# Graph attention layer on eight cores: ScalarE marks the second adjacency tile, VectorE interleaves products with the searches, SP reads the fallback flag ahead of the last store

## The chip, the cores and the metric

The kernel runs on the 8 cores of one Trainium2 chip, and each core computes 512 of the 4096 rows. The metric is the device time in microseconds (us) of the slowest core. Each engine (PE, the matrix engine; DVE, the vector engine; ACT, the scalar engine; POOL, GpSimd; SP, which issues DMAs) runs its own instruction stream in program order, and the engines wait for each other on semaphores. All streams are written by hand.

## What is computed

The reference is one graph transformer layer with 8 heads of 16 columns. Cut to what matters:

```python
qkv = layer_norm(x, g1, be1) @ w_qkv               # x: 4096 x 128
scores = einsum('nhd,mhd->hnm', q, k) * SCALE
scores = where(adj != 0, scores, -inf)             # adj: 4096 x 4096, sparse
out = einsum('hnm,mhd->nhd', softmax(scores), v)
x = x + out @ w_proj + b_proj
return x + gelu(layer_norm(x, g2, be2) @ w1 + b1) @ w2 + b2
```

A row has few neighbours, except for the first 13 rows of each core (the heavy ones).

## The kernel before, in words

Each core projects all 4096 tokens to keys and values, writes them to a table in DRAM, finds the neighbours of its own rows in the adjacency matrix, gathers their keys and values by index, and does the attention over these slots. The 512 own rows are four light tiles of 128 rows, A, B, C and E (s = 0 to 3); the heavy rows are spread over the 128 partitions of a fifth tile, H.

- **Table.** SP loads the tokens in groups; PE turns them (`turn`) and projects them (`project`), ACT scales the result out of PSUM (`keep`), DVE makes the statistics (`statistics`), SP stores keys and values. Groups 8 to 10 are the tokens of tile H, which POOL has gathered; their keys stay in SBUF.
- **Marks and codes.** The adjacency of a light tile comes in two halves of 1 MB (`load_adjacency`), through two buffers in turn. A half is made 0/1 by `mark(s, half)`: in the kernel before on DVE for tiles 0 and 1, on ACT for tiles 2 and 3. SP issues a half of tile 3 only when the same half of tile 1 is marked. DVE's `leave_out_own(s)` takes out the diagonal. Then PE sums the marks, weighted, into PSUM (`codes(s)`, two banks, matmuls of lines 717 to 731).
- **Search.** DVE's `search(s)` takes the 8 largest codes of each part with MAX8 (line 1248), splits them, and writes the indices of the slots. `codes(s+1)` waits until the MAX8s of `search(s)` have read the one pair of banks.
- **Gather.** POOL gathers one slot of all 128 rows per indirect DMA (line 607), 35 in all and in order: slots 12 to 18 and 18 to 26 after the table is stored and A is searched, 26 to 34 and 34 to 36 after B, 38 to 40 after C, 40 to 47 and 47 to 49 after E. Neighbouring tiles share slots.
- **Attention over slots.** For each piece of a tile DVE multiplies keys and queries (line 1326) and reduces over a head's columns (line 1331): `products`. Then it adds the mask, takes the maximum (`slot_scores`) and subtracts it (`subtract_max`); ACT makes the exponentials (`slot_exp`); DVE weighs the values (`weigh_values`, line 1374); PE sums over the slots (`sum_slots`, line 747); DVE divides (`finish_attention`). For tile H the maximum goes through PE twice (`share_heavy_max`), and the sums of H and A go into one PSUM region, H first.
- **Tail.** In two pairs of tiles (A and B, then C and E): turn, project, second layer norm (`tail_statistics`, `tail_norm`), feed forward with a GELU on ACT, store. ACT loads another function table before the GELU and again after it.
- **Fallback.** The searches also note whether some row had too many neighbours; the sum over the rows is a flag in SBUF (`dense_needed`, made by `reduce_flags` on DVE and a matmul). At its end every engine reads the flag and branches over a dense version, which doesn't run with these inputs.

The order around the change is that of DVE's stream (the last part of the listing), of PE's and ACT's streams, and of SP's end. In the kernel before each `products` call does the multiplication and right behind it its reduction, and `slot_scores` and `subtract_max` take one tile.

## Time and profile before

| | |
|---|---|
| three runs, median (all) | 144.71 us (143.86, 144.71, 151.99) |
| profiled execution, its own time | 145.22 us |
| its span on the slowest core (core 3) | 141.9 us |
| busy, share of the span: PE, DVE, ACT, POOL | 64%, 57%, 38%, 47% |
| chain that ended last, by engine | PE 46%, DVE 18%, DMA 13%, issue 11%, ACT 4% |

The span runs from the first to the last instruction of the core, so 3.3 us of the profiled time lie around it. All times in the rows are from the span's start on core 3, unless another core is named. The busy shares are averages over stages with different limits: the table (to about 40 us), the search (to about 85 us) and the attention with the tail (from there).

### The profile page before, as it was taken

Reading aid. Unit: us, or ns where it says so; the run is one execution under the profiler, and the core shown is the slowest. Engines: PE = TensorE matmul, PEld = TensorE weight load, DVE = VectorE, ACT = ScalarE, POOL = GpSimd, SP = SyncE. Lnnn points to the kernel's source line nnn. Section 1 sums busy time; section 2 is a strip of 40 time slices with the busy share of each in tenths; the row PEclk is TensorE's granted clock in tenths of the full one; section 3 lists DMA queues with packets and bytes.
Section 4 is the critical chain, followed back from the end, with each engine's and each line's share of the span. In section 5 each row is a group of like instructions: output and inputs, shape, how many; then the busy total and the mean of one; then the engine's idle time right before and its main releaser. Section 6 shows DMA issues by size and latency. Waiting matters only on the chain.

```text
span 141.9 us, 1543 instructions; the slowest of 8 cores (129.3 to 141.9 us)
## 1 busy us (share of the span) xinstructions
PE 90.3 (64%) x418; PEld 64.5 (45%) x418; DVE 81.6 (57%) x261; ACT 53.6 (38%) x116; POOL 66.7 (47%) x101
## 2 busy tenths in 40 slices
PE   6889964599896006602918608911998735996880
PEld 2357853485675002100303108801998514895570
DVE  4988997000870319697187189999971996003310
ACT  7669944785490003976500000010000226601640
POOL 6977788700006878788778208788900000000000
PEclk9999999559999955555555775775589995599999
DMA  4989996334259999999113200001100000000101
GB/s 109 203 294 323 316 348 229 150 150 187 111 173 261 243 289 314 321 348 313 39 32 89 64 0 23 19 6 45 34 0 0 0 0 5 0 0 0 37 2 51
DMA packets 8510, 18.21 MB, mean 128 GB/s; under 512 B 2203, under 2 KB 4887, under 8 KB 7474
## 3 DMA queue, kind: packets, MB, share of 16 engines
q1 hardware_dynamic: 6498, 16.07, 35.1%
q0 software_dynamic: 2000, 2.00, 5.7%
q8 instruction: 5, 0.08, 0.2%
q14 instruction: 7, 0.06, 0.2%
HBM read 16.85 MB, written 4.46 MB: 150 GB/s over the span
## 4 chain that ended last, share of the span: by engine, by line
PE 46%; DVE 18%; DMA 13%; issue 11%; ACT 4%; another core or an unknown queue 3%; SPq 2%; DVEq 0%; ACTq 0%
PE ps_kv L703 13%; PE ps_kv L747 11%; DMA adj_sb<-in_own_adj 9%; PE ps_c L720 6%; DMA x_sb<-in_table 4%; DVE s_raw L1331 3%; PE ps_t L690 3%; PE ps_c L717 2%; PE ps_kv L804 2%; PE ps_c L804 2%; DVE stage L1326 2%; PE ps_kv L811 1%; PE ps_t L811 1%; ACT stage L989 1%
## 5 line engine op out<-in xcount | busy, mean ns | idle before, releaser
L607 POOL DMA_INDIRECT kv<-keys_values,index x35 | 41.2, 1178 | 31.0 <-DMA keys_values<-stage 15.6
L703 PE MATMUL ps_kv<-w_centred,x_t 128*128 128x256 f32 (+1 forms) x86 | 24.1, 429 | 5.6 <-ACT x_t L974 4.5
L703 PEld LDWEIGHTS ps_kv<-w_centred,x_t 128*128 128x128 f32 x86 | 17.2, 210 | 9.5 <-ACT x_t L974 5.0
L1248 DVE MAX8 cand<-ps_c 128x8 int32<-128x128 f32 (+1 forms) x14 | 5.9, 460 | 20.2 <-PE ps_c L731 13.8
L717 PE MATMUL ps_c<-position,ones_half 1*128 1x512 f16 x8 | 4.3, 540 | 17.2 <-DVE nonzero L1169 9.4
L989 ACT ACTIVATE stage<-ps_kv,rstd 128x256 f32<-128x256 f32 x28 | 11.2, 469 | 5.8 <-PE ps_kv L703 5.3
L601 POOL DMA_INDIRECT x_raw<-in_table,index x10 | 11.3, 1129 | 3.6 <-issue 2.7
L747 PE MATMUL ps_kv<-stage,light_ident 128*128 128x136 f32 x46 | 8.0, 352 | 6.3 <-DVE stage L1374 6.3
L747 PEld LDWEIGHTS ps_kv<-stage,light_ident 128*128 128x128 f32 x46 | 7.8, 257 | 6.5 <-DVE stage L1374 6.5
L1169 DVE TENSOR_SCALAR nonzero<-adj_sb 128x2048 bf16<-128x2048 int32 x4 | 4.9, 1236 | 9.9 <-DMA adj_sb<-in_own_adj 9.9
L717 PEld LDWEIGHTS ps_c<-position,ones_half 1*128 1x128 f16 x8 | 0.8, 97 | 19.9 <-issue 10.2
L1007 ACT ACTIVATE nonzero<-adj_sb 128x2048 bf16<-128x2048 uint32 x4 | 7.7, 1914 | 2.9 <-issue 1.7
L720 PE MATMUL ps_c<-nonzero,fold_weights 128*128 128x512 bf16 x18 | 8.8, 624 | 0.0
L747 PE MATMUL ps_kv<-prod_h,heavy_rows 128*128 128x136 f32 x22 | 5.0, 418 | 5.5 <-DVE prod_h L1374 5.5
L996 ACT ACTIVATE log_var<-mean_var,eps_col 128x4 f32<-128x4 f32 (+1 forms) x11 | 3.4, 312 | 13.0 <-DVE mean_var L1294 13.0
L1382 DVE RECIPROCAL inv_sum<-ps_kv 128x16 f32<-128x16 f32 x2 | 0.5, 258 | 12.7 <-PE ps_kv L747 12.7
L747 PEld LDWEIGHTS ps_kv<-prod_h,heavy_rows 128*128 128x128 f32 x22 | 4.8, 319 | 6.3 <-DVE prod_h L1374 6.3
L1019 ACT COPY attn_t<-ps_t 128x256 f32<-128x256 f32 x2 | 0.7, 372 | 18.2 <-PE ps_t L760 18.2
L974 ACT COPY x_t<-ps_t 128x512 f32<-128x512 f32 (+1 forms) x11 | 6.3, 574 | 3.2 <-PE ps_t L690 1.7
L1290 DVE BATCH_NORM_STATS2 stat<-x_sb 128x6 f32<-128x128 f32 x32 | 6.8, 274 | 0.4 <-DMA x_sb<-in_table 0.4
L1012 ACT ACTIVATE stage<-s_msk 128x184 f32<-128x184 f32 x1 | 0.4, 357 | 17.4 <-DVE s_msk L1353 17.4
L989 ACT ACTIVATE kv<-ps_kv,rstd 128x256 f32<-128x256 f32 x15 | 6.4, 479 | 0.1
(208 smaller groups left out, 191.9 us busy)
## 6 DMA issues: line engine op xcount, KB each, us to landing
adj_sb<-in_own_adj SPq DMA_DIRECT2D x8, 1024.0 KB, 7.5
keys_values<-stage SPq DMA_DIRECT2D x7, 512.0 KB, 2.8
x_sb<-in_table SPq DMA_DIRECT2D x8, 256.0 KB, 6.2
kv<-keys_values,index POOLq DMA_INDIRECT x35, 3.3
keys_values<-kv SPq DMA_DIRECT2D x4, 128.0 KB
w_sb<-in_w SPq DMA_DIRECT2D x2, 256.0 KB
adj_sb<-in_heavy_adj SPq DMA_DIRECT2D x1, 256.0 KB, 2.9
out<-x SPq DMA_DIRECT2D x2, 128.0 KB, 2.1
```

The source lines that it names most:

```text
L601: pool.indirect_dma_start(x_raw[:, j, :], None, table, bass.IndirectOffsetOnAxis(ap=index[:, j:j + 1], axis=0), bounds_check=TABLE_ROWS - ...
L607: pool.indirect_dma_start(kv[:, j, :], None, kv_dram, bass.IndirectOffsetOnAxis(ap=index[:, j:j + 1], axis=0), bounds_check=N - 1, oob_is_ ...
L703: mm = nc.tensor.matmul(bank[:, cols[0]:cols[1]], x_t[q % 2][:, at:at + P], weights, start=True, stop=True)
L717: nc.tensor.matmul(ps_c[:, cols], ones_half[:], position[:, cols], start=True, stop=False)
L720: nc.tensor.matmul(ps_c[:, cols], weights[:, k, :], marks[:, first:first + BANK], start=False, stop=False)
L747: mm = nc.tensor.matmul(ps_sum(pair)[:, row, :], weights[:], prod[t][:, j, :], start=(first and j == 0), stop=(last and j == TILES[t].all ...
L804: nc.tensor.matmul(ps_f[f], w1_sb[:, f * P:(f + 1) * P], h2_t[:], start=True, stop=True).then_inc(e_ff1_ready, 1)
L974: nc.scalar.copy(x_t[q % 2][:, cols], ps_t[q % 2][:, cols]).then_inc(turned_kept, 1)
L989: ins = nc.scalar.activation(kept_keys_values(i), bank[:, at:at + 2 * D], ACT.Identity, scale=rstd[:, i:i + 1])
L1007: nc.scalar.activation(nonzero[s % 2][:, cols], adj_sb[s % 2][:, cols].bitcast(U32), ACT.Sign).then_inc(marked[s], 1)
L1248: nc.vector.max(cand[:, 8 * c:8 * c + 8], codes).then_inc(cands_found, 1)
L1290: ins = nc.vector.bn_stats(stat6[:, i, :], tokens(i))
```

## The change

There are three edits.

1. ACT marks tile 1 too, behind its last `keep`, and does H's exponentials between the marks of tiles 1 and 2. DVE loses the two marks; the statistics of the token groups 9 and 10 move ahead of `search(0)`.
2. DVE's order between the searches is new. H's products and maximum come between `search(0)` and `search(1)`, A's three pieces each before a search, H's values are weighed between `search(1)` and `search(2)`. PE's order follows: the maximum of H ahead of `codes(1)`, and the sums of H between `codes(1)` and `codes(2)`. Behind the searches `products`, `slot_scores` and `subtract_max` take several pieces or tiles and go through them step by step, and C's and E's pieces move forward.
3. SP reads the flag between the two stores, and the wait for the stores moves behind the branch.

```diff
-            for i in range(PAIRS):
-                store(i, i)
-            wait_stores(PAIRS)
+            store(0, 0)
             sp.wait_ge(flag_made, 1)
-            with sp.If(sp.value_load(dense_needed[0:1, 0:1], min_val=0, max_val=P) > 0):
+            dense_rows = sp.value_load(dense_needed[0:1, 0:1], min_val=0, max_val=P)
+            store(1, 1)
+            with sp.If(dense_rows > 0):
+                wait_stores(PAIRS)
...
                 wait_stores(2 * PAIRS)
+            wait_stores(PAIRS)
...
-            codes(1)
             pe.wait_ge(sums_made, 5)
             pe.wait_ge(kv_kept, len(BANKS_FILLED))
+            share_heavy_max()
+            codes(1)
+            sum_slots(H, heavy_rows, last=False)
             codes(2)
-            share_heavy_max()
             codes(3)
-            sum_slots(H, heavy_rows, last=False)
...
+            mark(1, 0)
+            mark(1, 1)
+            slot_exp(H)
             mark(2, 0)
             mark(2, 1)
             mark(3, 0)
             mark(3, 1)
-            slot_exp(H)
...
-            def products(t, n):
+            def products(*pieces):
...
+                for t, n in pieces:
...
+                    nc.vector.tensor_tensor(into, kv[:, first:last, 0:D],
...
+                for t, n in pieces:
...
+                    nc.vector.tensor_reduce(
...
-            search(0)
-            mark(1, 0)
-            mark(1, 1)
-            leave_out_own(1)
             statistics(9)
             statistics(10)
             note_own_edges()
             add_query_bias(LIGHT, 3)
-            search(1)
+            search(0)
             add_query_bias([H], banks_of(8)[0])
-            products(H, 0)
-            leave_out_own(2)
+            products((H, 0))
             slot_scores(H)
-            search(2)
             share_heavy_max()
+            leave_out_own(1)
             subtract_max(H)
-            leave_out_own(3)
             for q in range(TABLE_GROUPS):
                 dve.wait_ge(kv_stored[q], 64 if q == 0 else 16)
-            products(A, 0)
+            products((A, 0))
+            search(1)
+            weigh_values(H)
+            leave_out_own(2)
+            products((A, 1))
+            search(2)
+            leave_out_own(3)
+            products((A, 2))
             search(3)
-            weigh_values(H)
             reduce_flags()
-            products(A, 1)
-            products(A, 2)
-            slot_scores(A)
-            subtract_max(A)
-            products(B, 0)
-            products(B, 1)
-            slot_scores(B)
-            subtract_max(B)
+            products((B, 0), (B, 1))
+            slot_scores(A, B)
+            subtract_max(A, B)
+            products((C, 0))
             weigh_values(A)
             weigh_values(B)
...
-            products(C, 0)
-            products(C, 1)
+            products((C, 1), (E, 0))
             finish_attention(0)
-            products(E, 0)
+            products((E, 1))
+            slot_scores(C, E)
+            subtract_max(C, E)
             tail_statistics(0)
-            products(E, 1)
-            slot_scores(C)
-            subtract_max(C)
+            weigh_values(C)
             tail_norm(0)
-            slot_scores(E)
-            subtract_max(E)
-            weigh_values(C)
             weigh_values(E)
```

How the instructions stand on the engines, at three places. In these rows `stage` and `x_sb` are buffers that the products of A, and of B and C, reuse; the line numbers of the kernel after are 3 to 13 higher.

On DVE, before, behind the last instruction of `search(3)`:

```order
L1283 TENSOR_TENSOR worst<-found 128x7
L1374 TENSOR_TENSOR prod_h<-kv,prod_h 128x5x128
L1374 TENSOR_TENSOR prod_h<-kv,prod_h 128x6x128
L1427 TENSOR_REDUCE worst_of_row<-worst 128x1
L1429 TENSOR_SCALAR too_many<-worst_of_row 128x1
L1326 TENSOR_TENSOR stage<-kv,queries 128x8x128
L1331 TENSOR_REDUCE s_raw<-stage 128x64
L1326 TENSOR_TENSOR stage<-kv,queries 128x8x128
L1331 TENSOR_REDUCE s_raw<-stage 128x64
L1340 TENSOR_TENSOR s_msk<-s_raw,slot_bias 128x184
L1343 TENSOR_REDUCE s_max<-s_msk 128x8
L1353 TENSOR_TENSOR s_msk<-s_msk,s_max 128x184
```

The same place on DVE after the change:

```order
L1288 TENSOR_TENSOR worst<-found 128x7
L1440 TENSOR_REDUCE worst_of_row<-worst 128x1
L1442 TENSOR_SCALAR too_many<-worst_of_row 128x1
L1333 TENSOR_TENSOR x_sb<-kv,queries 128x8x128
L1333 TENSOR_TENSOR x_sb<-kv,queries 128x3x128
L1341 TENSOR_REDUCE s_raw<-x_sb 128x64
L1341 TENSOR_REDUCE s_raw<-x_sb 128x24
L1351 TENSOR_TENSOR s_msk<-s_raw,slot_bias 128x184
L1351 TENSOR_TENSOR s_msk<-s_raw,slot_bias 128x88
L1355 TENSOR_REDUCE s_max<-s_msk 128x8 x2
L1365 TENSOR_TENSOR s_msk<-s_msk,s_max 128x184
L1365 TENSOR_TENSOR s_msk<-s_msk,s_max 128x88
```

The weighing of H (`prod_h`) and two pieces of A (`stage`) have moved ahead of the last search; A's and B's scores now go in pairs.

On PE, before, from the end of `codes(1)` to the maximum of H:

```order
L731 MATMUL ps_c<-nonzero,fold_weights 128x512
L717 MATMUL ps_c<-position,ones_half 128x512
L720 MATMUL ps_c<-nonzero,fold_weights 128x512 x3
L724 MATMUL ps_c<-nonzero,fold_weights 128x256
L726 MATMUL ps_c<-nonzero,fold_weights 128x128
L728 MATMUL ps_c<-others,fold_weights 128x128
L717 MATMUL ps_c<-position,ones_half 128x512
L720 MATMUL ps_c<-nonzero,fold_weights 128x512 x3
L731 MATMUL ps_c<-nonzero,fold_weights 128x512
L737 MATMUL ps_kv<-ident,s_max 8x128
L739 MATMUL ps_kv<-ident,heavy_max_wide 128x8
```

The same place on PE after the change:

```order
L734 MATMUL ps_c<-nonzero,fold_weights 128x512
L750 MATMUL ps_kv<-prod_h,heavy_rows 128x136 x11
L720 MATMUL ps_c<-position,ones_half 128x512
L723 MATMUL ps_c<-nonzero,fold_weights 128x512 x3
L727 MATMUL ps_c<-nonzero,fold_weights 128x256
L729 MATMUL ps_c<-nonzero,fold_weights 128x128
L731 MATMUL ps_c<-others,fold_weights 128x128
L720 MATMUL ps_c<-position,ones_half 128x512
L723 MATMUL ps_c<-nonzero,fold_weights 128x512 x3
L734 MATMUL ps_c<-nonzero,fold_weights 128x512
```

The eleven sums of H now stand between the two sets of codes, and the two small matmuls of H's maximum have gone from behind `codes(2)` to the place ahead of `codes(1)`.

On DVE, before, around the division that ends the attention of A and B:

```order
L1331 TENSOR_REDUCE s_raw<-x_sb 128x56
L1382 RECIPROCAL inv_sum<-ps_kv 128x16
L1387 TENSOR_TENSOR attn<-ps_kv,inv_sum 128x256
L1326 TENSOR_TENSOR prod_e<-kv,queries 128x7x128
L1331 TENSOR_REDUCE s_raw<-prod_e 128x56
L1398 BN_STATS e_stat<-ps_t 128x6 x2
L1402 BN_AGGR e_mean_var<-e_stat 128x2 x2
L1407 COPY x_0<-ps_t 128x256
```

The same place on DVE after the change:

```order
L1333 TENSOR_TENSOR x_sb<-kv,queries 128x7x128
L1333 TENSOR_TENSOR prod_e<-kv,queries 128x7x128
L1341 TENSOR_REDUCE s_raw<-x_sb 128x56
L1341 TENSOR_REDUCE s_raw<-prod_e 128x56
L1395 RECIPROCAL inv_sum<-ps_kv 128x16
L1400 TENSOR_TENSOR attn<-ps_kv,inv_sum 128x256
L1333 TENSOR_TENSOR prod_e<-kv,queries 128x3x128
```

E's larger piece (`prod_e`, 7 slots) has moved from behind the division to the place ahead of it.

## Rows read from the trace of the kernel before

**Rows 1.** Cores: span and mean granted TensorE clock of two cores.

```profile
core 3: 141.9 us, clock 0.782
...
core 7: 129.3 us, clock 0.801
```

**Rows 2.** The chain that ended last, one piece: start us, us, what.

```profile
98.99 10.56 PE ps_kv L747 x68
```

**Rows 3.** Timeline of DVE, 52 to 103 us: start, us, instruction, [idle before <-releaser].

```profile
52.83 1.23 DVE L1169 TENSOR_SCALAR nonzero<-adj_sb 128x2048 bf16<-128x2048 int32 x1 [4.68 <-DMA adj_sb<-in_own_adj]
...
62.73 1.63 DVE L1326 TENSOR_TENSOR prod_h<-kv,queries 128x1408 f32<-128x1408 f32 x1
...
71.19 0.70 DVE L1248 MAX8 cand<-ps_c 128x8 int32<-128x512 f32 x1 [1.65 <-PE ps_c L731]
...
81.83 0.70 DVE L1248 MAX8 cand<-ps_c 128x8 int32<-128x512 f32 x1 [3.04 <-remote]
...
84.97 1.69 DVE L1374 TENSOR_TENSOR prod_h<-kv,prod_h 128x640 f32<-128x640 f32 x2
...
86.85 1.21 DVE L1326 TENSOR_TENSOR stage<-kv,queries 128x1024 f32<-128x1024 f32 x1
...
91.75 0.37 DVE L1340 TENSOR_TENSOR s_msk<-s_raw,slot_bias 128x184 f32<-128x184 f32 x1
...
97.32 3.29 DVE L1374 TENSOR_TENSOR stage<-kv,stage 128x1408 f32<-128x1408 f32 x2
...
102.29 0.53 DVE L1326 TENSOR_TENSOR x_sb<-kv,queries 128x384 f32<-128x384 f32 x1
```

**Rows 4.** Timeline of ACT, 55 to 118 us.

```profile
55.55 0.30 ACT L996 ACTIVATE log_var<-mean_var,eps_col 128x4 f32<-128x4 f32 x1 [13.03 <-DVE mean_var L1294]
...
59.58 1.93 ACT L1007 ACTIVATE nonzero<-adj_sb 128x2048 bf16<-128x2048 uint32 x1
...
68.26 1.91 ACT L1007 ACTIVATE nonzero<-adj_sb 128x2048 bf16<-128x2048 uint32 x1 [0.81 <-issue]
...
116.92 1.28 ACT L1086 ACT_TABLE_LOAD   x1
```

**Rows 5.** Timeline of PE, 66 to 119 us.

```profile
66.40 0.58 PE L717 MATMUL ps_c<-position,ones_half 1*128 1x512 f16 x1 [7.23 <-issue]
...
70.52 0.63 PE L731 MATMUL ps_c<-nonzero,fold_weights 128*128 128x512 bf16 x1
...
79.77 0.52 PE L731 MATMUL ps_c<-nonzero,fold_weights 128*128 128x512 bf16 x1
...
85.84 4.97 PE L747 MATMUL ps_kv<-prod_h,heavy_rows 128*128 128x136 f32 x22 [5.55 <-DVE prod_h L1374]
...
118.83 2.07 PE L804 MATMUL ps_kv<-h_t,w_sb 128*128 128x256 f32 x4 [2.50 <-ACT h_t L1032]
```

**Rows 6.** Timeline of POOL: the 15th, 22nd, 27th and 35th gather.

```profile
62.91 2.32 POOL L607 DMA_INDIRECT kv<-keys_values,index  x1 [0.35 <-issue]
...
73.11 0.99 POOL L607 DMA_INDIRECT kv<-keys_values,index  x1 [0.27 <-issue]
...
85.53 1.12 POOL L607 DMA_INDIRECT kv<-keys_values,index  x1 [6.36 <-DVE index L1214]
...
97.91 1.89 POOL L607 DMA_INDIRECT kv<-keys_values,index  x1 [0.27 <-issue]
```

**Rows 7.** Line 607 alone: all 35 gathers, nanoseconds, and their landing.

```profile
L607 POOL DMA_INDIRECT kv<-keys_values,index x35: 994/999/2316, 43.2 to 97.9; - x35
...
DMA to landing us min/median/max: 2.8/3.3/3.8
```

**Rows 8.** Windows of 1 us: us, PE busy, PEld, DVE, ACT, POOL, PEclk, DMA share, GB/s.

```profile
90.00:91.00 1.00, 1.00 (x9) 0.83 (x8) 0.97 (x2) 0.00 (x0) 0.73 (x2) 0.86 0.07 14
118.00:119.00 1.00, 0.17 (x1) 0.17 (x2) 1.00 (x3) 0.77 (x2) 0.00 (x0) 0.50 0.00 0
```

**Rows 9.** The end of SP's queue: its last store, and its wait for it.

```profile
138.32 0.39 SPq L518 DMA_DIRECT2D out<-x  x1
...
SPq L527 <- DMA out<-x: 2.0, 1, 2.0
```

More of the change, by code:

```diff
@@ L1335, in slot_scores @@
-            def slot_scores(t):
-                r = TILES[t]
+            def products(*pieces):
+                made = {}
+                for t, n in pieces:
+                    r, (first, last) = TILES[t], PIECES[t][n]
+                    if t == H:
+                        dve.wait_ge(kv_kept, len(BANKS_FILLED))
+                        dve.wait_ge(queries_made, 2)
+                    else:
+                        for g, (a, b) in enumerate(GATHERS):
+                            if a < last and first < b:
+                                dve.wait_ge(kv_in[g], 16 * (b - a))
+                    into = prod[t][:, r.inside((first, last)), 0:D]
+                    nc.vector.tensor_tensor(into, kv[:, first:last, 0:D],
+                                            queries[:, t, :].unsqueeze(1).broadcast_to([P, last - first, D]), ALU.mult
+                                            ).then_inc(prod_made, 1)
+                    products_made[0] += 1
+                    made[t, n] = products_made[0]
+                for t, n in pieces:
+                    r, (first, last) = TILES[t], PIECES[t][n]
+                    dve.wait_ge(prod_made, made[t, n])
+                    nc.vector.tensor_reduce(
+                        s_raw[t][:, r.inside((first, last)), :],
+                        prod[t][:, r.inside((first, last)), 0:D].rearrange("p s (h d) -> p s h d", d=HD), AX.X, ALU.add
+                        ).then_inc(s_raw_made, 1)
@@ new lines, in slot_scores, with subtract_max @@
+                for t in tiles:
+                    dve.wait_ge(s_msk_made, t + 1)
+                    nc.vector.tensor_reduce(s_max[:, t, :], s_msk[t][:].rearrange("p s h -> p h s"), AX.X, ALU.max
+                                            ).then_inc(s_max_made, 1)
+            def subtract_max(*tiles):
+                for t in tiles:
+                    dve.wait_ge(s_max_made, t + 1)
+                    row_maximum = s_max[:, t, :]
+                    if t == H:
+                        dve.wait_ge(heavy_max_ready, 1)
+                        row_maximum = ps_max[:, 0:HEADS]
+                    nc.vector.tensor_tensor(s_msk[t][:], s_msk[t][:],
+                                            row_maximum.unsqueeze(1).broadcast_to([P, TILES[t].all, HEADS]),
+                                            ALU.subtract).then_inc(s_sub_made, 1)
```

37 lines of the change are left out of this document (5 added, 32 removed).

## The prediction

> **What bounds the kernel now.** I read the cores first: core 3 is the slowest with 141.9 us, and it sets the time; core 7 is done after 129.3 [rows 1]. Then the chain that ended last and the timelines of the engines on core 3. Four things are to be seen.
>
> First, the search waits for data: DVE marks the second half of tile 1 at 52.83, and its idle time before ended with that DMA [rows 3]. Nothing in the change makes this arrive earlier.
>
> Second, from there to 84.97, when the last search is done, DVE mostly waits for PE's codes: 1.65 us before the MAX8 at 71.19 and 3.04 before that at 81.83 [rows 3]. In the same stretch there is work on DVE that doesn't need the searches that are still to come.
>
> Third, this work then stands behind the last search: the weighing of H at 84.97, two pieces of A from 86.85, A's scores from 91.75, B's, and the weighing of A only at 97.32 [rows 3]. PE's sums of A and B wait for that and take 10.56 us from 98.99 as one piece of the chain [rows 2]; the sums are done at 109.55.
>
> Fourth, behind the last output row the core still needs time: SP issues its last store from 138.32 to 138.71, waits 2.0 for it [rows 9], and the span ends at 141.9.
>
> **The change, part by part.** The sum is made on the profiled execution: 145.2, its span 141.9 and 3.3 around it. The median of the three runs is 144.7, so I take off 0.5 at the end.
>
> *Marks on ACT: the codes of tile 1 come 0.7 later.* A half costs DVE 1.23 [rows 3], ACT 1.91 [rows 4]. ACT has to be free: it sat idle for 13.03 until DVE made the statistics of group 9 at 55.55, and from there to its first mark at 59.58 it needed 4.0 [rows 4]. These statistics now come ahead of the first search, so ACT starts 13 earlier and is free at about 46.6, 6 ahead of the arrival. H's products (1.63 and a reduction like it [rows 3]) and its maximum fit between 46.6 and 52.83. So `codes(1)` starts at about 55.1 and, since a set of codes takes 4.75 (66.40 to 70.52 + 0.63 [rows 5]), ends at 59.9. Tile 3's loads wait for these marks, 0.7 later, behind tile 2's transfers, which cover that; without that cover it costs 0.7. On core 7 the data come earlier, and ACT will be late there; it has 12.6 to spare [rows 1].
>
> *Sums of H between the codes.* A search ends 3.1 behind its second MAX8 (81.83 to 84.97 [rows 3]), so `search(1)` ends at 63.0. H's first half is weighed by 63.9 (half of 1.69 [rows 3]), and PE adds H up in 4.97 [rows 5], to 68.9. Now `codes(2)` waits for that. At the low clock, 1.2 GHz, it would end at 73.6. In the trace of before, PE started the same sums at 85.84 [rows 5], and in the microsecond from 90 the granted clock was 0.86 on average [rows 8], so 2.4 GHz came some 4.4 after the start. If it does so again, `codes(2)` runs in half the time and ends at 71.4. I take 72.0, the nearer to the row.
>
> *Last search.* `search(2)` ends at 75.2, `codes(3)` follows with 4.75 at the low clock and ends at 80.0. A's third piece is now ahead of `search(3)` and needs the 22nd gather. That was issued at 73.11 [rows 6] and lands up to 3.3 later [rows 7]; the 15th, at 62.91, started as its index came, so these gathers shift by the same 0.7: landing at 77.1. Product and reduction (1.21 each [rows 3]) end at 79.6, the second MAX8 is at 80.3, the search is done at 83.5. Before, DVE got its second bank at 81.83 although PE's last matmul of it was over at 80.29 by the profile (79.77 + 0.52 [rows 5]); the profile calls the releaser remote, and I don't know what these 1.5 us are. With them, and all codes at the low clock, the end is 86.3. I take 84.2: **-0.8**, bounds -1.5 and +1.3.
>
> *Work that moved away from behind the last search.* From 84.97 to the weighing of A at 97.32 are 12.35. Out of this go H's weighing and A's two pieces, 91.75 - 84.97 = 6.78 less some 0.3 for the two flag instructions that stay. C's first piece comes in, a product and a reduction of 0.53 each [rows 3]. Pairs save the short waits between dependent instructions, an estimated 0.3. That leaves 6.6: **-5.75**, the main term. DVE starts to weigh A at 90.8; PE starts at 92.4 and needs the same 10.56, since it is as idle before as it was, to 103.0.
>
> *C's and E's pieces ahead of the division.* DVE now stands at the 33rd gather before it may divide. The last nine gathers run from 85.53 to 99.80, 0.56 behind the last search [rows 6]; now they start at 84.8, and the 33rd has landed by about 98.9 (two gathers before the last, plus 2.8 to 3.3 [rows 7]). Two products and two reductions of 7 slots, 7/8 of 1.21 each, end at 103.1. That ties with PE's 103.0: cost 0, up to 2 if two more gathers are held up.
>
> *Tail.* From the end of the sums to the feed-forward matmul at 118.83 [rows 5] were 9.3. Out of it go E's large piece (2.1) and ACT's table load of 1.28 at 116.92 [rows 4], which now stands ahead of the second norm; into it come C's weighing (10 of 23 slots of 3.29 [rows 3], 1.4) and E's scores (three instructions, some 0.8 by the 0.37 at 91.75 for twice the slots). **-1.2**, bounds 0 and -1.9. From 118.83 on nothing changes.
>
> *SP.* Of the 3.2 behind the last store's issue, 2.0 are its landing; the other 1.2 hold the read of the flag, the branch and the end. The read now falls into the time before that store. **-0.6**, bounds 0 and -1.2.
>
> Sum: 145.2 - 0.8 - 5.75 - 1.2 - 0.6 = 136.9; for the median of the runs, **136.4 us**, 5.7% faster.
>
> *A rule that speaks against it.* The gather at 62.91 took 2.32 [rows 6] where the median is 0.999 [rows 7]; H's product ran on DVE from 62.73 to 64.36 [rows 3]. The Trainium skill (GPSIMD Engine Reference, Key points) says that GpSimd shares its SBUF interfaces with VectorE, with contention when a DVE instruction has two SBUF inputs; the trace agrees in that 2.32. By it, products put between the searches slow the very gathers that the next products need. That is the second and the last rival below, and there it is priced from rows.
>
> **Rivals.**
>
> *PE stays at the high clock (0.14).* The feed-forward matmuls started at 0.50 [rows 8], behind a stretch in which PE had little to do. That stretch is now shorter by the table load. Four such groups at 2.07 for two [rows 5] would take 2 less; with the early end of the search, 83.5, that is 134. Against it: at 118.83 the clock was low, and the stretch is still several microseconds.
>
> *The gathers become the bound (0.13).* DVE runs A's first two pieces and H's weighing, 4.0 us of two-input work, among the first 22 gathers, and loses two marks (2.5). If the net 1.5 and one more gather hold the 22nd up by 2.5, and the 33rd by 1, the time is 136.4 + 2.5 + 1 = 140. For it: the 2.32. Against it: two-input work among the last nine is as before.
>
> *The search eats the gain (0.07).* Both codes at the low clock, the 1.5 us again, and the gathers 2.5 late: the last search ends at 89 instead of 84.2, and without a gain in the tail 142.5 is left, within 2% of before. Then the wait of `codes(2)` for H's sums has taken the place of the work removed.
>
> *Slower (0.04).* POOL is held by DVE in more than half of the first 22 gathers. A's third piece then holds back `search(3)`, the last nine gathers and everything behind. The search ends 6.2 after the landing of the 22nd gather (2.4 + 0.7 + 3.1), so the kernel is slower than 147.6 from a landing at 89 on, 12 later than forecast. Twelve gathers at up to 1.3 more each would give 148 to 151. Against it: the two-input work in that window is about 6 us, and a gather waits only for what is running.
>
> **How the numbers follow.** The forecast has 0.62, the others 0.14, 0.13, 0.07 and 0.04. 2%, which is about what a measurement of this kernel can tell from no change, is 2.9 us: below 141.8 is faster, above 147.6 slower. So faster 0.89, same 0.07, slower 0.04. The range takes in the clock case with the best bounds of search and SP (132.5) and the gather case with a search end 1.3 later (141.2).
>
> **What would show it.** Right: on the slowest core ACT marks tile 1 at the arrival of the data, with no wait for its `keep`; PE's sums of H start some 4 after `codes(1)`, and the last search ends within 1.5 of 84; from there to the weighing of A are 6 to 7 us; PE's sums of A and B start near 92; the gap from the sums to the feed-forward matmul is near 8; SP has under 1 left behind the landing. Wrong: DVE waits for gathers ahead of A's third piece or C's second for more than 2 us; `codes(2)` starts later than 72; or the adjacency itself arrives later, which would move everything.

## The result, and the profile after

The changed kernel takes **135.56 us** (median of 4 runs, 134.86 to 136.57), the kernel before 144.29 beside it (142.64 to 151.99): 0.9437 of before, with a 95% interval from 0.9312 to 0.9561. The forecast was 136.4. In some executions a die's cores run at a lower clock; the ratios with an interval leave these out, and where too few others were left below, medians alone are given.

The cores, to be read beside [rows 1]:

```profile
core 1: 132.5 us, clock 0.826
...
core 3: 131.5 us, clock 0.816
...
core 7: 126.1 us, clock 0.817
```

Core 1 is now the slowest; tile 1's second half arrives there at 52.32, so its clock times can be read against core 3's before, where it arrived at 52.83 [rows 3]. VectorE's timeline on core 1:

```profile
59.28 1.09 DVE L1333 TENSOR_TENSOR stage<-kv,queries 128x896 f32<-128x896 f32 x1 [4.64 <-DMA kv<-keys_values,index]
...
61.41 1.29 DVE L1253 MAX8 cand<-ps_c 128x8 int32<-128x512 f32 x2
...
65.14 1.69 DVE L1387 TENSOR_TENSOR prod_h<-kv,prod_h 128x640 f32<-128x640 f32 x2
...
73.02 0.70 DVE L1253 MAX8 cand<-ps_c 128x8 int32<-128x512 f32 x1 [0.58 <-issue]
...
78.50 1.22 DVE L1333 TENSOR_TENSOR stage<-kv,queries 128x1024 f32<-128x1024 f32 x1 [2.69 <-DMA kv<-keys_values,index]
...
84.74 0.19 DVE L1440 TENSOR_REDUCE worst_of_row<-worst 128x1 f32<-128x34 f32 x1
...
90.85 3.28 DVE L1387 TENSOR_TENSOR stage<-kv,stage 128x1408 f32<-128x1408 f32 x2
...
98.19 1.09 DVE L1333 TENSOR_TENSOR x_sb<-kv,queries 128x896 f32<-128x896 f32 x1 [2.40 <-DMA kv<-keys_values,index]
...
102.67 0.26 DVE L1395 RECIPROCAL inv_sum<-ps_kv 128x16 f32<-128x16 f32 x1 [0.40 <-PE ps_kv L750]
```

The main term is there: from the end of the last search to the weighing of A are 6.1 (84.74 to 90.85) where 12.35 were. But VectorE has three waits for gathers that it did not have: 4.64 ahead of A's first product, 2.69 ahead of A's third, and 2.40 ahead of C's second. The last of them is the 33rd gather, which the forecast had counted in its tie with PE; it costs nothing, since VectorE still waits 0.40 for PE before it can divide, at 102.67. Two pieces of the chain that ended last belong to the other two:

```profile
50.20 8.96 DMA kv<-keys_values,index
...
75.72 2.69 DMA kv<-keys_values,index
```

The sixth gather, issued at 50.20, took 8.96 to land; the 22nd, issued at 75.72, took 2.69. From 50 to 59 the adjacency was still coming in, and the DMA engines were busy all the time (share 1.00, 314 GB/s):

```profile
50.00:59.00 9.00, 5.38 (x15) 1.91 (x15) 1.08 (x7) 4.09 (x3) 6.99 (x7) 0.50 1.00 314
```

This is not new with the change, and [rows 7] does not say otherwise. Its landing times, 2.8 to 3.8, look like those of all 35 gathers, but on core 3 the trace has the landing of only two, the last two:

```profile
L607 POOL DMA_INDIRECT kv<-keys_values,index x2: 1067/1480/1893, 96.6 to 97.9; - x2
...
DMA to landing us min/median/max: 2.8/3.3/3.8
```

On cores 4, 6 and 7 the same trace of the kernel before has all 35. The first fourteen on core 7, which load slots 12 to 26:

```profile
L607 POOL DMA_INDIRECT kv<-keys_values,index x14: 994/998/2212, 34.4 to 53.8; - x14
...
DMA to landing us min/median/max: 5.8/7.8/10.2
```

The other 21, issued from 55.1 on, took 2.3 to 4.1.

POOL's 15th gather in the changed kernel, on core 1, to be read beside the first of [rows 6]:

```profile
65.70 2.13 POOL L610 DMA_INDIRECT kv<-keys_values,index  x1 [4.35 <-DVE index L1219]
```

It waited 4.35 for the index of the late search, and then ran for 2.13 beside the weighing of H at 65.14. The Trainium skill (GPSIMD Engine Reference, Key points) names such a contention of GpSimd with two-input work of VectorE; the trace agrees again.

TensorE, its clock (PEclk, before the DMA share) and ScalarE:

```profile
66.01 4.39 PE L750 MATMUL ps_kv<-prod_h,heavy_rows 128*128 128x136 f32 x22 [6.75 <-DVE prod_h L1387]
70.34 0.38 PE L720 MATMUL ps_c<-position,ones_half 1*128 1x512 f16 x1
...
72.60 0.38 PE L734 MATMUL ps_c<-nonzero,fold_weights 128*128 128x512 bf16 x1
...
110.25 2.07 PE L807 MATMUL ps_kv<-h_t,w_sb 128*128 128x256 f32 x4 [0.66 <-ACT h_t L1035]
...
113.74 2.48 PE L750 MATMUL ps_kv<-x_sb,ident 128*128 128x136 f32 x20
```

```profile
69.00:70.00 1.00, 1.00 (x9) 1.00 (x9) 0.49 (x1) 0.00 (x0) 0.73 (x2) 0.86 0.04 3
...
71.00:73.00 2.00, 1.98 (x11) 0.69 (x8) 0.70 (x1) 0.00 (x0) 1.64 (x2) 1.00 0.05 9
113.00:115.00 2.00, 2.00 (x14) 1.88 (x13) 0.00 (x0) 1.51 (x3) 0.00 (x0) 0.84 0.00 0
```

```profile
52.32 1.91 ACT L1010 ACTIVATE nonzero<-adj_sb 128x2048 bf16<-128x2048 uint32 x1 [3.88 <-DMA adj_sb<-in_own_adj]
...
107.17 1.28 ACT L1091 ACT_TABLE_LOAD   x1
```

The clock rises during the sums of H (granted 0.86 from 69 to 70, 1.00 behind), and `codes(2)` runs at 2.4 GHz from 70.34 to 72.98. The sums of C, from 113.74, take 2.48. On core 3 before, where the granted clock was 0.50 until 124, they took:

```profile
122.41 3.47 PE L747 MATMUL ps_kv<-x_sb,ident 128*128 128x136 f32 x20
```

The feed-forward matmul starts at 110.25, 7.6 behind the sums' end at 102.65 (9.3 before), and the table load is out of its way. ScalarE marks as the data arrive.

The same stages on all cores, as means of cores 1 and 3, where tile 1 arrives latest and which nearly always set the time, and of cores 4 to 7. Stages run from the second mark of tile 1 to the end of the last search, then to the start of the weighing of A, of the first and the second division, and to the end. The last three rows are experiments, told below.

| | arrival to last search: 1, 3 | the same: 4 to 7 | to A's weighing (4 to 7) | to first division | to second | arrival to end: 1, 3 | 4 to 7 |
|---|---|---|---|---|---|---|---|
| before | 32.3 | 30.8 | 12.3 | 12.0 | 18.5 | 89.0 | 87.6 |
| after | 32.4 | 34.8 | 6.1 | 12.1 | 15.9 | 80.5 | 82.8 |
| work behind the search | 31.6 | 26.9 | 12.4 | 12.3 | 16.3 | 86.2 | 81.7 |
| old tail | 32.1 | 35.6 | 5.9 | 12.4 | 18.7 | 82.7 | 86.5 |
| codes first | 29.7 | 25.5 | 9.2 | 12.1 | 16.8 | 79.1 | 77.3 |

### The profile page after: what moved, and what is told of

Read it like the earlier page. It is cut to its first block, busy times and chain, and to the rows that moved or that the text cites. A ratio compares the mean times of both kernels' runs of the same rounds, so it can differ in the third digit from the quotient of the medians.

```text
span 132.5 us, 1542 instructions; the slowest of 8 cores (126.1 to 132.5 us)
## 1 busy us (share of the span) xinstructions
PE 85.9 (65%) x418; PEld 62.0 (47%) x418; DVE 78.2 (59%) x259; ACT 56.6 (43%) x118; POOL 64.6 (49%) x101
## 4 chain that ended last, share of the span: by engine, by line
PE 42%; DVE 21%; DMA 16%; issue 12%; ACT 4%; POOL 1%; SPq 1%; POOLq 0%; ACTq 0%; DVEq 0%
PE ps_kv L750 14%; PE ps_kv L706 12%; DMA kv<-keys_values,index 9%; DMA norm_cols<-in_norm 5%; DVE s_raw L1341 3%; DVE cand L1253 3%; DMA keys_values<-stage 3%; PE ps_kv L807 2%; PE ps_t L693 2%; PE ps_c L807 2%; DVE stage L1333 2%; PE ps_c L723 2%; DVE x_sb L1333 2%; POOL kv L610 1%; PE ps_kv L814 1%
## 5 line engine op out<-in xcount | busy, mean ns | idle before, releaser
L610 POOL DMA_INDIRECT kv<-keys_values,index x35 | 40.1, 1146 | 31.2 <-DMA keys_values<-stage 14.8
L706 PE MATMUL ps_kv<-w_centred,x_t 128*128 128x256 f32 (+1 forms) x86 | 23.2, 417 | 5.3 <-issue 4.1
L706 PEld LDWEIGHTS ps_kv<-w_centred,x_t 128*128 128x128 f32 x86 | 16.6, 203 | 8.9 <-issue 4.3
L1010 ACT ACTIVATE nonzero<-adj_sb 128x2048 bf16<-128x2048 uint32 x6 | 11.5, 1910 | 10.4 <-DMA adj_sb<-in_own_adj 8.0
L750 PE MATMUL ps_kv<-prod_h,heavy_rows 128*128 128x136 f32 x22 | 4.4, 382 | 6.8 <-DVE prod_h L1387 6.8
L1333 DVE TENSOR_TENSOR stage<-kv,queries 128x1024 f32<-128x1024 f32 (+1 forms) x3 | 3.5, 1181 | 7.4 <-DMA kv<-keys_values,index 7.3
L750 PEld LDWEIGHTS ps_kv<-prod_h,heavy_rows 128*128 128x128 f32 x22 | 4.2, 285 | 7.6 <-DVE prod_h L1387 7.6
L723 PE MATMUL ps_c<-nonzero,fold_weights 128*128 128x512 bf16 x18 | 7.5, 544 | 0.0
L674 PE MATMUL ps_c<-x_t 128*128 128x512 bf16 x14 | 4.7, 512 | 1.3 <-DVE x_t L1146 1.3
L750 PEld LDWEIGHTS ps_kv<-x_sb,ident 128*128 128x128 f32 x42 | 5.2, 193 | 0.1
```

What stands on the lines that cost most here:

```text
L610: pool.indirect_dma_start(kv[:, j, :], None, kv_dram, bass.IndirectOffsetOnAxis(ap=index[:, j:j + 1], axis=0), bounds_check=N - 1, oob_is_ ...
L706: mm = nc.tensor.matmul(bank[:, cols[0]:cols[1]], x_t[q % 2][:, at:at + P], weights, start=True, stop=True)
L723: nc.tensor.matmul(ps_c[:, cols], weights[:, k, :], marks[:, first:first + BANK], start=False, stop=False)
L750: mm = nc.tensor.matmul(ps_sum(pair)[:, row, :], weights[:], prod[t][:, j, :], start=(first and j == 0), stop=(last and j == TILES[t].all ...
L1010: nc.scalar.activation(nonzero[s % 2][:, cols], adj_sb[s % 2][:, cols].bitcast(U32), ACT.Sign).then_inc(marked[s], 1)
L1333: nc.vector.tensor_tensor(into, kv[:, first:last, 0:D], queries[:, t, :].unsqueeze(1).broadcast_to([P, last - first, D]), ALU.mult).then_i ...
```

## The experiments

**SP's end alone, in the kernel before.** Its new end is the one of the change.

```diff
-            for i in range(PAIRS):
-                store(i, i)
-            wait_stores(PAIRS)
+            store(0, 0)
             sp.wait_ge(flag_made, 1)
+            dense_rows = sp.value_load(dense_needed[0:1, 0:1], min_val=0, max_val=P)
+            store(1, 1)
```

> The kernel before with nothing but SP's new end. Forecast as it stands on record: 0.6 us less between the last store's landing and the end of the span (1.2 before). My theory since the trace of after, which has 1.4 there: SP's read of the flag was never on the path, something else ends the span behind the landing, and the gap stays between 1.1 and 1.5; time 1.000 of before, within 0.4%. By the forecast 0.996 and a gap near 0.6.

0.9923 of before, 0.9856 to 0.999. From the last addition on VectorE to the end of the span are 3.90 before and 3.78 here, means of eight cores: 0.1 less. SP's wait for PE's queue at the end on core 3, before (first) and here:

```profile
SPq L128 <- PEq L128: 0.2, 1, 0.2
```

```profile
SPq L128 <- PEq L128: 1.1, 1, 1.1
```

This wait at the very end has grown by about what the read no longer takes. The time came out lower than this 0.1; from where the rest would come, no stage shows, and the interval reaches to 0.999. The forecast's 0.6 isn't seen in the trace.

**Marks of tile 1 back on VectorE.**

```diff
-            mark(1, 0)
-            mark(1, 1)
             slot_exp(H)
...
+            mark(1, 0)
+            mark(1, 1)
             leave_out_own(1)
             subtract_max(H)
```

> The changed kernel, with tile 1's two marks back on VectorE, ahead of leave_out_own(1). By the forecast's first term codes(1) start 0.7 earlier and all behind them moves with it: 0.7 us faster than the changed kernel. My theory: DVE would only wait longer for the first gathers ahead of A's first product (4.64 in the changed kernel), the first MAX8 of tile 1 stays at 61.4 +- 0.5 on the slowest core, and the time stays within 0.4 us of the changed kernel (0.944 of before). A third: two gathers are held up by the marks, as in the kernel before, land later, and A's first product with them, 0.8 us slower.

0.9449 (0.9365 to 0.9534), the ratio of the changed kernel. VectorE on core 3:

```profile
60.38 1.09 DVE L1331 TENSOR_TENSOR stage<-kv,queries 128x896 f32<-128x896 f32 x1 [5.45 <-DMA kv<-keys_values,index]
```

The wait for the first gathers takes up what the marks give: on cores 1 and 3 the last search ends 31.9 behind the arrival, as in the changed kernel within 0.5. My theory holds: alone, the move of the marks shows no worth here.

**A's first product behind `search(1)`.**

```diff
-            products((A, 0))
             search(1)
             weigh_values(H)
+            products((A, 0))
             leave_out_own(2)
```

> The changed kernel with A's first products behind search(1) and H's weighing in place of ahead of search(1). Theory: the wait for the first gathers (4.64) is what makes search(1) end 2.1 later than forecast; without it search(1) ends at 63.0, PE's sums of H, both later searches and the weighing of A come 2 us earlier, and the time is 133.5 (0.93 of before). Rival: the gathers are the bound, POOL takes as long for its queue as before, and A's third product waits for the 22nd gather as much longer as search(1) came earlier; the last search moves by less than 0.7 and the time stays at 135.5 (0.944).

0.9568 (0.9487 to 0.9649): slower than expected by either. On cores 4 to 7 the theory is right: `search(1)` ends 10.4 behind the arrival (15.3 in the changed kernel), the last search 32.1, and the mean span is 123.9 in place of 127.2. On cores 1 and 3, too, `search(1)` ends 10.2 behind the arrival in place of 13.0. Yet core 1 takes 136.9. There, VectorE, TensorE and POOL:

```profile
76.91 1.30 DVE L1253 MAX8 cand<-ps_c 128x8 int32<-128x512 f32 x2 [9.90 <-remote]
```

```profile
67.89 0.38 PE L734 MATMUL ps_c<-nonzero,fold_weights 128*128 128x512 bf16 x1
```

```profile
73.22 1.00 POOL L610 DMA_INDIRECT kv<-keys_values,index  x1 [0.27 <-issue]
```

The last matmul of `codes(2)` ends at 68.27 by the profile; VectorE, which waits for these codes and nothing else, goes on at 76.91. It is a wait of the kind that the prediction could not explain: 1.5 us at 81.83 before [rows 3], 9.9 here. The Trainium skill (Perfetto Trace Analysis, Tensor Engine Instruction) says that a matmul's end in a profile is computed and its semaphore follows later; the trace agrees as to the order. The gap is mostly short: on core 1 of the changed kernel VectorE takes the last codes of tile 2 at 73.02, 0.04 behind the modelled end (72.60 + 0.38). Codes that come long behind that end I call late codes. They became the question of the other runs.

**Sums of H behind `codes(2)`.**

```diff
             codes(1)
-            sum_slots(H, heavy_rows, last=False)
             codes(2)
+            sum_slots(H, heavy_rows, last=False)
             codes(3)
```

> The changed kernel with PE's sums of H behind codes(2) in place of ahead of them. If the sums simply stand in the way of codes(2): codes(2) end 4.4 earlier and the whole search gains 4.4, time 131.2. Theory: codes(2) then run at 1.2 GHz for 4.75 and end near 68.8 in place of 73.0, the sums follow, codes(3) run at 2.4 GHz in 2.6 behind them; but A's third product then waits for the 22nd gather, which POOL can't issue before 73.5 (seven gathers behind the 15th at 65.7), so that the last search ends near 82.6, 2.1 earlier than 84.7, and the time is 133.5 (0.93 of before). If the clock doesn't rise with the sums, all codes take 4.75 and the gain is the same or smaller by 0.5.

0.9522 (0.944 to 0.9604), no gain. VectorE on core 4, which has no late codes:

```profile
67.82 0.70 DVE L1253 MAX8 cand<-ps_c 128x8 int32<-128x512 f32 x1 [1.65 <-PE ps_c L734]
...
75.69 1.26 DVE L1333 TENSOR_TENSOR stage<-kv,queries 128x1024 f32<-128x1024 f32 x1 [5.07 <-DMA kv<-keys_values,index]
```

The codes behave as expected: `codes(2)` in 4.75 at the low clock, `codes(3)` in 2.65 behind the sums. What they gain, A's third product waits for the 22nd gather (5.07). Of the size I was wrong: the last search doesn't end earlier at all (36.0 against 34.8 on cores 4 to 7), and on cores 1 to 3 VectorE waits up to 2.9 for late codes.

**Work taken out from between the searches.** The weighing of H and A's second and third product stand behind the last search again, the sums of H behind `codes(3)`.

```diff
             codes(1)
-            sum_slots(H, heavy_rows, last=False)
             codes(2)
             codes(3)
+            sum_slots(H, heavy_rows, last=False)
...
-            products((A, 0))
             search(1)
-            weigh_values(H)
             leave_out_own(2)
-            products((A, 1))
             search(2)
             leave_out_own(3)
-            products((A, 2))
+            products((A, 0))
             search(3)
+            weigh_values(H)
             reduce_flags()
+            products((A, 1))
+            products((A, 2))
```

> The changed kernel with the weighing of H and all three products of A taken out from between the searches again: A's first product ahead of search(3), the weighing of H and the other two behind it, PE's sums of H behind codes(3), as before the change; H's products and scores stay ahead of search(1), the marks on ScalarE, the tail new. By the forecast's main term (5.75 for this work) the time goes to 141 (0.98 of before). Theory since the trace of after: the work between the searches was paid for there, in waits for gathers and for the sums of H, and the search alone would end some 8 to 9 us earlier (near 76 on the slowest core in place of 84.7), so that 6.5 more behind it leave the time at 133 to 135.5 (0.93 to 0.94), no worse than the changed kernel; then it was the products of H ahead of search(1) that brought the gain.

140.66 us, median of 4 runs, beside 145.97 before; no interval. That is 0.964 of before; the changed kernel has 0.940 by its medians (135.56 to 144.29). So this version is some 3.5 us slower, in the direction of the forecast's 5.75, and my theory of 133 to 135.5 missed the time; the size is not settled by four runs. By the traces it is not that simple either. The second mark of tile 1, the last search's second codes and the weighing of A on core 7, in the changed kernel and here:

```profile
43.86 1.91 ACT L1010 ACTIVATE nonzero<-adj_sb 128x2048 bf16<-128x2048 uint32 x1 [1.38 <-DMA adj_sb<-in_own_adj]
```

```profile
75.06 1.29 DVE L1253 MAX8 cand<-ps_c 128x8 int32<-128x512 f32 x2
...
85.00 3.28 DVE L1387 TENSOR_TENSOR stage<-kv,stage 128x1408 f32<-128x1408 f32 x2
```

```profile
46.13 1.91 ACT L1010 ACTIVATE nonzero<-adj_sb 128x2048 bf16<-128x2048 uint32 x1 [2.94 <-DMA adj_sb<-in_own_adj]
```

```profile
69.73 0.70 DVE L1253 MAX8 cand<-ps_c 128x8 int32<-128x512 f32 x1 [1.65 <-PE ps_c L734]
...
85.36 3.28 DVE L1387 TENSOR_TENSOR stage<-kv,stage 128x1408 f32<-128x1408 f32 x2
```

From arrival to the weighing of A the changed kernel needs 41.1, this one 39.2. In the table: the search is 7.9 shorter on cores 4 to 7, the work behind it 6.3 longer. On cores 0 to 3 waits of 2.4 to 7.0 for late codes eat the shorter search (31.6 on cores 1 and 3), and there the time is set.

**VectorE's old order behind the scores of A** (pairs, C's first piece and the order around the norm taken back; the searches stay new).

```diff
-            slot_scores(A, B)
-            subtract_max(A, B)
-            products((C, 0))
+            slot_scores(A)
+            subtract_max(A)
+            slot_scores(B)
+            subtract_max(B)
...
-            products((C, 1), (E, 0))
+            products((C, 0))
+            products((C, 1))
             finish_attention(0)
...
```

> The changed kernel with VectorE's old order from the scores of A on: scores tile by tile, C's first product behind the weighing, the division of the first pair ahead of E's products, C's and E's scores around the norm. Forecast for this part: 1.2 more in the tail (the gap from the first pair's sums to the feed-forward matmul 9.3 in place of 7.6), 0.3 more for the pairs, 1.06 less ahead of the weighing of A. Theory: 0.4 to 1.2 slower than the changed kernel (0.947 to 0.952 of before). Rival: what the tail saves is given back by the later weighing of A, no difference within 0.3 (0.944).

136.96 us, median of 4 runs, beside 145.97 before; no interval. By medians that is 0.938, no slower than the changed kernel: the expected 0.4 to 1.2 do not show in the time. The stages are clearer: from the first to the second division 18.7 in place of 15.9, on cores 1 and 3 as on 4 to 7. TensorE on core 7 here, and in the changed kernel:

```profile
106.53 2.08 PE L807 MATMUL ps_kv<-h_t,w_sb 128*128 128x256 f32 x4 [2.50 <-ACT h_t L1035]
...
110.10 3.42 PE L750 MATMUL ps_kv<-x_sb,ident 128*128 128x136 f32 x20
```

```profile
104.09 2.08 PE L807 MATMUL ps_kv<-h_t,w_sb 128*128 128x256 f32 x4 [0.66 <-ACT h_t L1035]
...
107.43 2.48 PE L750 MATMUL ps_kv<-x_sb,ident 128*128 128x136 f32 x20
```

Two things come together: the matmuls start earlier, and the sums of C behind them run at the high clock (2.48) and not partly at the low one (3.42).

**A's first and third product both moved behind.**

```diff
             leave_out_own(3)
-            products((A, 2))
             search(3)
             reduce_flags()
+            products((A, 2))
```

(and A's first product as above.)

> The changed kernel with A's first products behind search(1) and the weighing of H (as in the run before), and the third behind search(3). Theory: search(3) no longer waits for A's third product and the 22nd gather: the last search ends 2.5 earlier than in that run on most cores, and the product costs 2.45 behind it, so the weighing of A comes at the same time within 0.7 and the last nine gathers 2.5 earlier, which nobody waits for more than 1; time as in that run on undisturbed cores, or up to 1 less. Rival: the gathers behind the last search are the bound, and their 2.5 are gained in full (2 less than in that run).

0.9761 (0.9658 to 0.9864). On cores 4 to 7 the last search ends 30.6 behind the arrival, 1.5 earlier than with the first product alone, and the weighing of A starts 39.2 behind it (38.2 there): no gain, as in the theory. In every run core 1 or 3 takes 9 or more longer than the cores 4 to 7; in the trace it is core 3, where VectorE waits 8.4 for late codes.

**Four moves together, codes first.** A's three products each one search later, `leave_out_own(2)` right behind `search(1)`, `codes(2)` ahead of the sums of H.

```diff
             codes(1)
+            codes(2)
             sum_slots(H, heavy_rows, last=False)
-            codes(2)
...
-            products((A, 0))
             search(1)
+            leave_out_own(2)
             weigh_values(H)
-            leave_out_own(2)
-            products((A, 1))
+            products((A, 0))
             search(2)
             leave_out_own(3)
-            products((A, 2))
+            products((A, 1))
             search(3)
             reduce_flags()
+            products((A, 2))
```

> The changed kernel with four moves: A's first products behind search(1) and H's weighing, the second between search(2) and search(3), the third behind search(3); leave_out_own(2) right behind search(1), and PE's codes(2) ahead of the sums of H. Theory from the two runs before (first gathers late, sums of H in the way of codes(2)): behind the end of search(1) the last search needs 14 (23 with A's first products moved alone), then 9 to the weighing of A, and PE's sums end 35 behind search(1) in place of 41; the time falls by 5 against that run on cores whose codes arrive undisturbed, 130 to 132 on the slowest core (0.91 of before). Rival: POOL, with 21 gathers of 1.27 in a row behind search(1), becomes the bound: the second products of C wait for the 33rd gather until 30 behind search(1), and the gain is 2 or less (0.935). Third: PE's codes reach VectorE late again on cores 0 to 3 and the time stays at 136.

0.9401 (0.9307 to 0.9495), the third outcome. Three of its cores:

```profile
core 2: 129.6 us, clock 0.824
core 3: 132.6 us, clock 0.827
...
core 5: 119.6 us, clock 0.836
```

Cores 4 to 7 gain 5.5 from arrival to end against the changed kernel. VectorE on core 2 has two late codes of tile 3, which on core 5 follow at once:

```profile
75.37 1.30 DVE L1253 MAX8 cand<-ps_c 128x8 int32<-128x512 f32 x2 [9.58 <-remote]
```

```profile
65.66 1.29 DVE L1253 MAX8 cand<-ps_c 128x8 int32<-128x512 f32 x2
```

**What holds the codes: three runs.** In all traces late codes fall on cores 0 to 3 alone, and the three longest waits for them (8.4 to 9.9) end 3.1 to 3.7 behind the start of the last gather of a batch. So POOL holds the gathers behind `search(1)` in the version above, in three ways:

```diff
             pool.wait_ge(index_made, 4)
+            pool.wait_ge(cands_found, sum(r.chunks for r in TILES))
             gather(2)
```

> The version with four moves (codes(2) first), with one wait more: POOL issues the ten gathers behind search(1) only when VectorE has read all codes of tile 3. Question: what delays PE's increments for codes(2) and codes(3) on cores 0 to 3, by up to 9.9 in the runs before, always until about 1 behind the landing of the last gather of a batch. Theory, gathers in flight hold them: with none in flight no increment is late by more than 0.1 on any core, the last search ends 15.5 to 16.5 behind search(1) on all eight, and the spans of the cores 0 to 3 lie no further from the others than their data arrive later (6 for cores 1 and 3); the time itself is then longer, about 11 behind the other version on an undisturbed core (131 to 134 there, 138 to 141 on the slowest), since A and B wait for their gathers. Rival, the gathers have nothing to do with it: one to three of the cores 0 to 3 have an increment late by 1 to 10 as before.

0.9773 (0.9579 to 0.9967). No late code of tile 2 or 3 on any core; the last search ends 25.7 behind the arrival on cores 1 and 3 as on 4 to 7. The one late code is of tile 1 on core 3, with gathers of the first batch in flight:

```profile
60.82 0.70 DVE L1254 MAX8 cand<-ps_c 128x8 int32<-128x512 f32 x1 [3.83 <-remote]
...
73.77 1.29 DVE L1254 MAX8 cand<-ps_c 128x8 int32<-128x512 f32 x2
```

In the second run the same wait stands ahead of the 19th gather only.

```diff
-            def gather(n):
+            def gather(n, hold_at=None):
                 for j in range(*GATHERS[n]):
+                    if j == hold_at:
+                        pool.wait_ge(cands_found, sum(r.chunks for r in TILES))
...
-            gather(2)
+            gather(2, hold_at=30)
```

> The same version, POOL holding only the last six of the ten gathers (from the 19th on) until VectorE has read all codes of tile 3. If gathers in flight hold PE's increments, those of codes(3) are on time on all cores and those of codes(2) late by 2 at most; the weighing of A comes 28 behind the end of search(1) in place of 25 on undisturbed cores, 123 to 125 there, and 128 to 132 on the slowest core: 0.90 to 0.92 of before. If they don't, the time is 3 more than without the hold: 139 (0.96).

0.9424 (0.9233 to 0.9616). `codes(3)` come on time on all cores, `codes(2)`, with four gathers in flight, cost VectorE waits of 2.0 and 0.8 on core 1 and one of 2.6 on core 3. The theory holds in the trace; the time misses, since the hold costs more than it saves: on cores 1 and 3 the last search ends 27.0 behind the arrival in place of 29.7, and the weighing of A starts 13.0 behind that in place of 8.5. In the third run POOL waits only until the weights have landed:

```diff
             pool.wait_ge(index_made, 4)
+            pool.wait_ge(weights_in, 16 * WEIGHT_LOADS)
             gather(2)
```

> The version with four moves (codes(2) first), POOL holding the ten gathers behind search(1) only until the last of the bulk loads, the weights behind tile 3, has landed (65 to 68 on cores 1 and 3). Theory: the increments are held where gathers are issued into the bulk stream; in the changed kernel, whose 15th gather starts at 65.7, just behind it, none was late although gathers were in flight. Then none is late here for codes(2) and codes(3), the last search of core 1 ends near 76, the weighing of A comes near 88.5 in place of 90.85, and the time is 132 to 134 (0.915 to 0.93 of before), 2 below the changed kernel. Rival, any gather in flight can hold them, and the changed kernel was lucky: codes(3), whose end falls among the gathers, are late by 2 to 10 on some of the cores 0 to 3 and the time is 135 to 139.

0.9345 (0.9168 to 0.9521). POOL on core 1, and VectorE's codes of tiles 2 and 3 on core 2, where the data came last this time:

```profile
66.05 1.00 POOL L610 DMA_INDIRECT kv<-keys_values,index  x1 [8.24 <-DMA bias_rows<-in_biases]
```

```profile
68.89 0.70 DVE L1254 MAX8 cand<-ps_c 128x8 int32<-128x512 f32 x1 [0.56 <-PE ps_c L735]
74.02 1.29 DVE L1254 MAX8 cand<-ps_c 128x8 int32<-128x512 f32 x2
```

None of tile 2 or 3 is late on any core, though gathers are in flight during `codes(3)`. So in this version the late codes come with the gathers that are issued before the bulk loads have landed. Such gathers do not always bring them: the expectation puts the 15th gather of the changed kernel, at 65.70 on core 1, just behind the bulk loads, but ScalarE got the last half of tile 3 there only at 66.81, and no code was late.

```profile
66.81 1.91 ACT L1010 ACTIVATE nonzero<-adj_sb 128x2048 bf16<-128x2048 uint32 x1 [0.84 <-DMA adj_sb<-in_own_adj]
```

What else it takes is not known; there is one trace of each version, two of the changed kernel. The median of 137.05 misses the 132 to 134; the interval of the ratio still reaches into the 0.915 to 0.93 forecast. A and B now wait for their gathers: on cores 4 to 7, 14 from the last search to the weighing in place of 9.

**The changed kernel once more,** on that chip.

> The changed kernel once more, unaltered, to be read beside the version above on one chip: 0.944 of before, 135 to 137, and in its trace no increment of PE later than 0.1 for codes(2) and codes(3). If any gather in flight can hold them, one of the cores 0 to 3 shows a late one this time.

0.9281 (0.8946 to 0.9615), median 135.97, and again no late code of tiles 2 and 3 on any core. None of the versions is faster than the changed kernel by more than these comparisons can tell.

## Why the prediction was right, and where it was not

The time is right to 0.8 us, by terms that miss in both directions: that the total came out so near is in part luck. On cores 1 and 3, from the arrival of tile 1's second half:

- **Last search: -0.8 forecast, +0.1 measured.** The first half of this step is right: marks without a wait for `keep`, `codes(1)` to 59.25 (59.9 forecast). The step that failed is `search(1)` at 63.0, 10.2 behind the arrival. It ended at 65.14, because A's first product stands ahead of it and waits for gathers, the last of which landed 8.96 after its issue. The sum had no term for this wait. For the later gathers it used 3.3 as the longest landing, which in [rows 7] is the median, 3.8 the longest, of two late gathers; cores 4, 6 and 7 of the same trace showed 5.2 to 10.2 for the first fourteen. With A's first product moved behind it, `search(1)` does end 10.2 behind the arrival on cores 1 and 3. The clock then gave a part back, as argued (`codes(2)` over at 72.98, 72.0 forecast), and A's third product waited 2.69 for the 22nd gather. That is a sign that the text itself had listed as one against it, as is the 2.40 ahead of C's second. The 2.69 cost little, since `codes(3)` were done at 80.52 and the product and its reduction at 80.98.
- **Work moved from behind the search: -5.75, measured -6.2.** Right as a reading of the path. The runs add what the sum did not ask: this work is paid for between the searches, in waits for gathers and for the sums of H. On cores 4 to 7 the version without it there is no slower to the weighing of A (39.3 against 40.9 behind the arrival). There the gain comes from the tail, and from what else stands ahead of the searches now: with the marks and H's products there, but without the work between them, the last search ends 26.9 behind the arrival, 3.9 earlier than before; which of the two gives that was not tried in that version. On cores 1 and 3, which set the time, the moved work pays: 38.5 to the weighing of A against 44.0 without it, where late codes hold up the search. In the traces of the changed kernel no code of tiles 2 and 3 is late.
- **Sums of A and B: 0 forecast, +0.2 measured,** and the tie with C's and E's products held: VectorE waited 0.40 for PE at 102.67.
- **Tail: -1.2 forecast, -2.6 measured,** beyond the bound of -1.9. The gap shrank by 1.7. The other 1 is the clock: the sums of C run at 2.4 GHz sooner, 0.84 granted in the stretch from 113, and take 2.48 where they took 3.47 on core 3 before. The text had put the clock into a rival and the time from 118.83 on at nothing. Half of the rival's 2 us came, but not its way: the feed-forward matmuls still take 2.07, and the clock rises sooner behind them. Why it does was not tried. With VectorE's old order the stage is 18.7 again, though the time of that run does not show it.
- **SP: -0.6 forecast, -0.1 measured.** A wait for PE's queue at the end takes the place of the read: on core 1 of the changed kernel 1.4 are left behind the landing, where under 1 was to show that the term is right.

Of the rivals, that of the gathers came nearest: VectorE waited for them at three places, though one wait, for C's second product, cost nothing and the longest was one that the rival didn't name. It was not seen in the time, because the tail gave more than forecast. The 1.5 us of unknown origin at 81.83 were late codes. What delays the codes, and why on cores 0 to 3 only, stays open. The recording of the trace itself could have a part in it: many landings are missing on just these cores (17 of 84 DMAs have one on core 3 before, 69 on core 4). That was not tested.

## What to carry to other kernels

Work that is moved into a wait is free only if its own inputs are there: look at when its transfers were issued and what else the DMA engines carried then, not at the landing times of quieter stretches. Before a smallest, middle and longest time is used, look how many events stand behind it, and whether another core has more. When a chain is shortened, compare stages from the arrival of the data and on the cores that set the time as well as on the others, since equal totals can hide a stage that grew by as much as another shrank.

## What the runs showed of the hardware

- Gathers of 128 rows took 5.8 to 10.2 to land when issued while the adjacency filled the DMA engines, and 2.3 to 4.1 when issued at its end or later (core 7 before, busy share 0.99 from 35 to 55 and 0.14 from 60 to 85; 8.96 and 2.69 on core 1 of the changed kernel).
- VectorE saw codes of TensorE up to 9.9 late on cores 0 to 3 and never on 4 to 7. With the ten gathers behind `search(1)` held until the bulk loads had landed no code of tiles 2 and 3 was late on any core, in one trace; gathers issued into these loads did not always make codes late.
- A gather that starts beside a two-input instruction of VectorE ran 2.13 where 1.00 is usual; ScalarE's mark at 52.32 held none.
